# Graph network, edge scores: a quarter of the head sums on ScalarE, the linear share added three groups later

**Profile.** How to read it: one execution, slowest core, us unless ns; L and a number is a source line. 1 busy time by engine, 2 the same in 40 slices (tenths; PEclk the granted TensorE clock), 3 DMA queues, 4 the chain that set the end, 5 groups by cost and what they waited for, 6 DMA issues and landing times. The chain is left out here.

```text
span 3993.0 us, 40889 instructions
## 1 busy us (share of the span) xinstructions
PE 3380.4 (85%) x12635; PEld 1911.5 (48%) x12636; DVE 2308.6 (58%) x3331; ACT 1346.9 (34%) x2945; POOL 2040.3 (51%) x1879
## 2 busy tenths in 40 slices
PE   6888977999919999557598799999999972999994
PEld 6885433444405544334475344444444452445552
DVE  8862246999976777710323688888888842011111
ACT  0121103555510000211231577777777741000000
POOL 2777776777636777767677444444444402000002
PEclk9999988999959999769698899999999995999997
DMA  2002027888867777356211433333333306232422
GB/s 86 3 3 45 3 44 204 233 230 230 210 115 222 221 215 213 83 163 212 67 10 10 131 91 91 92 95 95 93 91 91 93 15 217 102 118 80 155 77 85
DMA packets 242715, 462.36 MB, mean 116 GB/s; under 512 B 104792, under 2 KB 115120, under 8 KB 242311
## 3 DMA queue, kind: packets, MB, share of 16 engines
q0 software_dynamic: 120000, 305.04, 29.5%
q1 hardware_dynamic: 120263, 151.20, 11.9%
q10 hardware_dynamic: 2304, 4.20, 0.3%
HBM read 410.92 MB, written 48.61 MB: 115 GB/s over the span
## 5 line engine op out<-in xcount | busy, mean ns | idle before, releaser
L2721 PE MATMUL edges_sum_p<-edges_msg,edges_hot 128*125 128x512 f32 x1408 | 618.9, 592 | 1.6 <-DVE all_XT L2589 1.6
L2529 POOL DMA_INDIRECT edges_rows_g<-T,edges_idx x352 | 436.4, 1240 | 151.9 <-issue 82.3
L170 POOL DMA_INDIRECT rec<-sent_recs,sent_place x330 | 403.1, 1221 | 193.5 <-issue 101.0
L170 POOL DMA_INDIRECT rec<-sent_recs,all_place x320 | 388.2, 1213 | 147.5 <-issue 107.6
L1417 POOL DMA_INDIRECT gat_xl<-XL,gat_recs x360 | 353.4, 982 | 181.9 <-issue 107.2
L1774 PE MATMUL sums_sum_p<-gat_xl,sums_hot 128*125 128x512 f32 x720 | 401.7, 651 | 40.5 <-issue 38.9
L2066 PE MATMUL moe_up_p<-moe_xt,moe_W 128*128 128x512 f32 (+10 forms) x1280 | 397.8, 473 | 6.8 <-DMA moe_W<-in_L_ffn_W 4.5
L2721 PEld LDWEIGHTS edges_sum_p<-edges_msg,edges_hot 128*125 128x125 f32 x1408 | 257.9, 188 | 300.3 <-issue 300.3
L2708 PE MATMUL edges_w_p<-filters_wf,edges_ht 128*128 128x512 f32 x704 | 321.6, 600 | 6.1 <-ACT edges_w_p L2657 6.1
L2066 PEld LDWEIGHTS moe_up_p<-moe_xt,moe_W 128*128 128x128 f32 x1280 | 241.0, 193 | 166.3 <-issue 91.5
L2645 ACT ACTIVATE edges_msg<-edges_msg,edges_recs 128x128 f32<-128x128 f32 x1056 | 317.8, 387 | 3.4 <-DVE edges_msg L2578 3.4
(11 more groups left out here) (476 smaller groups left out, 5917.5 us busy)
## 6 DMA issues: line engine op xcount, KB each, us to landing
moe_W<-in_L_ffn_W SPq DMA_DIRECT2D x16, 1024.0 KB, 8.3
moe_W<-in_L_ffn_w_gate SPq DMA_DIRECT2D x8, 2048.0 KB, 7.7
moe_W<-in_L_ffn_w_up SPq DMA_DIRECT2D x8, 2048.0 KB, 13.6
moe_W<-in_L_ffn_w_down SPq DMA_DIRECT2D x8, 2048.0 KB, 18.5
scores_rows_r<-scores_rows SPq DMA_DIRECT2D x15, 750.0 KB
moe_rows<-moe_zeros SPq DMA_DIRECT2D x1, 6400.0 KB
gat_xl<-XL,gat_recs POOLq DMA_INDIRECT x360, 3.8
edges_rows_g<-T,edges_idx POOLq DMA_INDIRECT x352, 3.6
```

The source lines that it names most:

```text
L170: self.nc.gpsimd.indirect_dma_start(out=self.dram[:, :], out_offset=IndirectOffsetOnAxis(ap=self.place[:, j:j + 1], axis=0), in_=self.recs ...
L2529: nc.gpsimd.indirect_dma_start(out=rows_g[:, b, q, :], out_offset=None, in_=table[:, :], in_offset=IndirectOffsetOnAxis(ap=idx[:, b, q:q + ...
L2721: last = nc.tensor.matmul(sum_p[0:TR, part * 512:(part + 1) * 512], hot[:, b, q], msg[:, b, q, F1 + part * 512:F1 + (part + 1) * 512], sta ...
```

**Timings so far.**

- median of 3 runs: 3990.64 us (3989.33 to 3995.79)
- the profiled execution: 3994.82 us, span 3993.0 us
- edge scores, weighing of the first and last group starts: 644.8 and 1122.2 us
- VectorE: weighing, sum, add of the last quarter, linear share: 2.278, 2.286, 0.691, 0.192 us, once a group
- ScalarE: copy of two quarters, of one, of the linear columns: 1.012, 0.565, 0.221 us, once a group
- ScalarE: two activations for the one-hot matrix: 0.722 us each, once a group
- from 850 to 900 us: TensorE, VectorE, ScalarE, GpSimd busy: 50.00, 49.38, 28.30, 35.06 us
- granted TensorE clock there: 1.00 of full speed

**Computes.**

```python
x_l = (x @ W_l).reshape(n, H, C)
x_r = (x @ W_r).reshape(n, H, C)
m = jax.nn.leaky_relu(x_l[src] + x_r[dst], negative_slope=0.2)
alpha = jnp.einsum('ehc,hc->eh', m, att)
```

**Modification.** ScalarE sums the products of the last quarter, head by head, with eight activations (Copy with an accumulator output) that write their column of `alpha`; it does so for group n - 2 at the end of its work on group n. VectorE sums the first three quarters only. The linear share is added for group n - 3 in a function of its own, behind the scoring of group n - 1, and `linear` has six buffers. The first copy into a `z` buffer now waits for VectorE's sum (`reduced`), the add into its last quarter for ScalarE's sum (`quarter_summed`).

```diff
-        linear = s.sb("linear", [P, NZ, Q, H])
-        linear_kept = s.sem("linear_kept")
+        NL = 6
+        linear = s.sb("linear", [P, NL, Q, H])
+        linear_kept, quarter_summed = s.sem("linear_kept"), s.sem("quarter_summed")
...
                     if n >= NZ:
-                        dve.wait_ge(scored, n - NZ + 1)
+                        dve.wait_ge(quarter_summed, n - NZ + 1)
...
-                    nc.vector.tensor_reduce(alpha[:, n, :].rearrange("p (q h) -> p q h", q=Q),
-                                            z[:, b].rearrange("p q (h d) -> p q h d", h=H), AX.X, ALU.add).then_inc(reduced, 1)
+                    nc.vector.tensor_reduce(alpha[:, n, 0:(Q - 1) * H].rearrange("p (q h) -> p q h", q=Q - 1),
+                                            z[:, b, 0:Q - 1].rearrange("p q (h d) -> p q h d", h=H), AX.X, ALU.add
+                                            ).then_inc(reduced, 1)
+
+                def finish(n):
+
                     dve.wait_ge(reduced, n + 1)
+                    dve.wait_ge(quarter_summed, n + 1)
                     dve.wait_ge(linear_kept, n + 1)
                     nc.vector.scalar_tensor_tensor(out=alpha[:, n, :].rearrange("p (q h) -> p q h", q=Q),
-                                                   in0=linear[:, n % NZ], scalar=0.2,
+                                                   in0=linear[:, n % NL], scalar=0.2,
...
                     add(n)
                     if n:
                         score(n - 1)
+                    if n >= 3:
+                        finish(n - 3)
                 score(G0 - 1)
+                for n in range(G0 - 3, G0):
+                    finish(n)
...
+                def sum_quarter(n):
+                    act.wait_ge(weighed, n + 1)
+                    for h in range(H):
+                        products = z[:, n % NZ, Q - 1, h * HD:(h + 1) * HD]
+                        last = nc.scalar.activation(products, products, ACT.Copy,
+                                                    accum_out=alpha[:, n, (Q - 1) * H + h:(Q - 1) * H + h + 1])
+                    last.then_inc(quarter_summed, 1)
...
                     if n >= NZ:
-                        act.wait_ge(scored, n - NZ + 1)
+                        act.wait_ge(reduced, n - NZ + 1)
...
-                    nc.scalar.copy(linear[:, n % NZ], xl[n % NB][:, :, D:W]).then_inc(linear_kept, 1)
+                    if n >= NL:
+                        act.wait_ge(scored, n - NL + 1)
+                    nc.scalar.copy(linear[:, n % NL], xl[n % NB][:, :, D:W]).then_inc(linear_kept, 1)
...
                     nc.scalar.copy(z[:, n % NZ, HQ], z_p[:, HQ * D:(HQ + 1) * D]).then_inc(z_copied, 1)
+                    if n >= 2:
+                        sum_quarter(n - 2)
+                sum_quarter(G0 - 2)
+                sum_quarter(G0 - 1)
```

**Outcome.** The kernel needs nearly the same time, 0.27% less.

The changed kernel takes 3980.68 us (median of 8 runs, 3973.13 to 3983.44) against 3990.14 us of the kernel before on the same chip: a ratio of 0.9973 with a 95% interval of 0.9964 to 0.9981, which is 8 to 14 us. The profiled execution has a span of 3978.0 us.

The account below looks back on a forecast made before the run. VectorE was taken to bound the edge scores at 5.35 us a group, then TensorE at 5.17: 0.16 to 0.18 us times 90, about 15 us less. It predicted 3977 us, range 3971 to 4027.

Parts of the forecast that it names:

- TensorE at 5.17 us is the new limit, 15 us to gain.: Edge scores: TensorE sets 5.17 us a group against 5.35, 0.16 to 0.18 us times 90, about 15 us.
- A sum by head costs ScalarE 0.25 us, so eight fit under TensorE's pace.: ScalarE in the edge scores: eight 128x64 sums of 0.25 us beside 2.9 us present work, 4.9 us a group.
- the other side named: ScalarE sums drain before read-out, 0.36 us each: 5.8 us a group, 36 us more, 4027 us; chance of slower 0.35.
- VectorE's relief is the 0.57 us of the moved quarter.: VectorE in the edge scores: a quarter of the sum removed, 0.57 us a group, leaving about 4.8.
- The late linear share costs nothing on the path, and the stages behind start earlier by the same amount.: Linear share with six buffers, end of the edge scores: no cost on the path, later stages start earlier by the loop's gain.

**Why the prediction was right, and what it missed.**

The kernel was predicted at 3977 us and took 3980.68, ratio 0.9973 (0.9964 to 0.9981). The forecast lay 1.4 us above its own sum: 15 us off 3990.64 are 3975.6.

The cause of the gain: before, VectorE set the pace of the edge scores at 5.35 us a group. The change takes it to 4.70 us of work, and TensorE then sets 5.17 us. The loop, from the start of the first group's weighing to that of the last, is 461.5 us instead of 477.4. About a third of that was lost again at the end of the stage, so that the time fell by 9.5 us. The proof is on both sides: with one of three one-hot products left out of every quarter, the kernel before did not move (3991.07 against 3989.72 us), while the changed kernel fell to 3967.24 us and its loop by a further 14.6 us, to GpSimd's pace of 5.02 us.

- **TensorE at 5.17 us is the new limit, 15 us to gain.** Right: 5.17 us from group to group, 15.9 us in the loop.
- **A sum by head costs ScalarE 0.25 us, so eight fit under TensorE's pace.** Right: the activation (0.244 us) and the read of the accumulator (0.189 us) overlap, 0.24 us from sum to sum. A pair at 0.36 us would by the prediction's sum have made the kernel slower, which was the other side named; no run shows such a pair.
- **VectorE's relief is the 0.57 us of the moved quarter.** Incomplete. The sum fell by 0.53 us, but VectorE also lost 0.12 us of waiting between its sum and the linear share that reads it. With the linear share late alone, and no work moved to ScalarE, the loop was already 8.6 of the 15.9 us shorter (5.22 us a group) and the kernel took 3985.77 against 3989.72 us. With the quarter moved alone the loop was 11.5 us shorter and the kernel took 3982.17. The two do not add, as TensorE's 5.17 us are the floor. Up to the first long scans of the next stage the quarter alone brought 9.9 us and both parts 10.4: in these profiles the late linear share brings next to nothing once the quarter is moved.
- **The late linear share costs nothing on the path, and the stages behind start earlier by the same amount.** This step failed. The loop ended 15.5 us earlier, the scans of the next stage began 10.0 us earlier. Beside VectorE's end there is a chain of DMA: the scores of groups 60 to 83 are stored, then read back together with those of 30 to 59, and the last store (groups 84 to 89) has landed only when these reads are through. Its landing took 11.4 us instead of 5.7. In all six profiles with the loads in this place it landed 26.2 to 27.4 us after the store of groups 60 to 83 had, whenever VectorE was done. With the reading of groups 30 to 59 moved forward the landing fell to 2.07 us in both kernels, and their tails (from the start of the last weighing to the scans) differed by only 0.2 us instead of 5.5. That was no gain in time: the load held up the loop, and these kernels took 3991.94 and 3999.45 us where the kernel before took 3993.18.

The lateness has a share in this. The store of groups 60 to 83 waits for the linear share of group 83. It was issued at 1091.2 us, 10.4 us after the last gather (1080.8), and landed 14.5 us after that gather. Before, it was issued 0.8 us after the last gather (1094.8) and landed 11.5 us after it; with the quarter alone, 0.6 and 12.4 us. So the late share put some 2 to 3 us into the tail, an estimate from these three profiles; the tail is 22.2 us with the quarter alone and 26.1 in the changed kernel.

The profiled spans are 15.0 us apart, not 10: the stages behind, which the change does not touch, took 2842.8 us in one profile and 2837.8 in the other (from the scans to the start of the last addition). In six further profiles of the same stages it was 2835.2 to 2846.1, so 5 us there are the spread of single executions. The medians' 9.5 us agree with the 10.0 us of the stage.

**What to carry to other kernels.**

Work out each engine's time a group by starts, not by durations: an instruction that reads the result of the one before it starts later than one that doesn't, and taking that dependency apart shortened the loop here by 8.6 us, where moving a quarter of the sum to another engine did by 11.5. Before crediting a shorter loop with its whole gain, follow what comes after its last iteration: stores and the loads that read them back in the same queue have a pace of their own. When two changes relieve the same engine, look for the engine that stands just behind it, for they will not add.

**What the runs showed of the hardware.**

A ScalarE activation with an accumulator output over 128x64 is two instructions in the trace, 0.244 and 0.189 us long, and eight such pairs run at 0.24 us each. The read of the accumulator does not wait for the end of its activation in the records: it starts 0.15 us after the activation's start.

On VectorE, the linear share started 2.32 us after the start of the 2.286 us sum when it waited for it, and 2.20 us when it was added for an older group, whose sum was long done: 0.12 us for a link. The Trainium skill, page "VectorE: DVE Perf Modes", section "The DRAIN you can't avoid", reports of a series of tensor copies that "the semaphore costs nothing extra here". There a semaphore behind every copy was compared with one behind the last. Here the semaphore is signalled and waited for in both kernels, and what differs is whether the wait is for the instruction just before. For this pair of a sum and a small operation that wait cost 0.12 us in the two traces, and for such a pair the measurement decides.

A store of 96 KB landed 2.07 us after its issue when the loads ahead of it in the queue were through, and 5.7 (before), 7.5 (quarter moved alone) or 11.4 us (changed) after it when they were not. The loads, 484 and 383 KB in packets of some 11 KB, went at 26 GB/s and took 6.2% of the 16 DMA engines in the changed kernel from 1105 to 1112 us.
